# Output projection of an attention layer: two products of 384 and 192 columns per head written as three of 192

**Profile.** How to read it: one execution, slowest core, us unless ns; L and a number is a source line. 1 busy time by engine, 2 the same in 40 slices (tenths; PEclk the granted TensorE clock), 3 DMA queues, 4 the chain that set the end, 5 groups by cost and what they waited for, 6 DMA issues and landing times. The chain is left out here.

```text
span 1807.3 us, 35135 instructions
## 1 busy us (share of the span) xinstructions
PE 1651.0 (91%) x11986; PEld 1587.1 (88%) x11986; DVE 1246.5 (69%) x3748; ACT 937.3 (52%) x1912; POOL 678.2 (38%) x664
## 2 busy tenths in 40 slices
PE   7999799999999999999999999999998628888885
PEld 6999689999999999999999999999998628777874
DVE  5678356777777777777777777777777746665663
ACT  1345345555555555555555655555554515554553
POOL 0345112133322233333232333323233225887787
PEclk9999899999999999999999999999999859998997
DMA  5965321242222322222222222222214235776775
GB/s 221 330 203 182 91 53 41 57 141 73 68 59 55 78 75 63 69 69 60 53 78 75 63 69 69 64 52 75 76 55 111 78 105 106 123 125 111 115 125 70
DMA packets 199830, 170.98 MB, mean 95 GB/s; under 512 B 88414, under 2 KB 186952, under 8 KB 198984
## 3 DMA queue, kind: packets, MB, share of 16 engines
q1 hardware_dynamic: 162104, 126.12, 25.7%
q0 software_dynamic: 28512, 33.33, 10.7%
q10 hardware_dynamic: 9040, 9.29, 1.7%
HBM read 92.32 MB, written 70.52 MB: 90 GB/s over the span
## 5 line engine op out<-in xcount | busy, mean ns | idle before, releaser
L1755 POOL DMA_INDIRECT out<-m_ys,m_pl x152 | 239.1, 1573 | 86.3 <-issue 43.3
L1013 ACT ACTIVATE qk<-fr 128x384 f32<-128x384 f32 x276 | 135.1, 492 | 140.8 <-PE fr L805 140.7
L1178 POOL DMA_INDIRECT m_pay<-pz,idx x138 | 136.8, 992 | 141.4 <-issue 137.9
L1157 POOL TENSOR_TENSOR rstd<-ve,mhalf 128x3 f32<-128x3 f32 x46 | 41.3, 898 | 390.1 <-DVE ve L115 390.1
L497 PE MATMUL acc<-wk,xb 128*128 128x194 f32 x784 | 144.4, 339 | 6.0 <-DMA xb<-in_xw 3.7
L857 PE MATMUL bk<-wo,o_hi 96*128 96x384 f32 x483 | 142.8, 359 | 0.0
L844 PEld LDWEIGHTS bk<-bd,v 128*96 128x96 f32 x1104 | 130.3, 166 | 11.3 <-DVE bd L1261 6.3
L1474 DVE SCALAR_TENSOR_TENSOR logit<-lg,pos 32x256 f32<-32x256 f32 x276 | 115.8, 420 | 35.0 <-DMA pos<-rel_d 20.5
L844 PE MATMUL bk<-bd,v 128*96 128x128 f32 x1104 | 134.3, 276 | 6.0 <-DVE bd L1261 6.0
L899 PE MATMUL bk<-lin,hT 128*128 128x192 f32 x828 | 138.4, 326 | 0.8 <-ACT hT L1017 0.8
L497 PEld LDWEIGHTS acc<-wk,xb 128*128 128x128 f32 x784 | 132.1, 195 | 7.1 <-DMA xb<-in_xw 4.1
(11 more groups left out here) (312 smaller groups left out, 4911.8 us busy)
## 6 DMA issues: line engine op xcount, KB each, us to landing
xb<-in_xw SPq DMA_DIRECT2D x49, 512.0 KB, 4.1
m_pl<-m_pay SPq DMA_DIRECT2D x152, 130.0 KB, 2.5
rel_d<-relp SPq DMA_DIRECT2D x69, 252.0 KB
qk<-qk SPq DMA_DIRECT2D x276, 48.0 KB, 1.9
pos<-rel_d SPq DMA_DIRECT2D x69, 128.0 KB, 4.9
h<-hs SPq DMA_DIRECT2D x23, 288.0 KB, 3.9
hres<-hs SPq DMA_DIRECT2D x23, 288.0 KB, 3.2
out<-hres SPq DMA_DIRECT2D x23, 288.0 KB, 3.0
```

Of the source, the lines that this page charges most:

```text
L1013: act.activation(out, inp, func, **kw).then_inc(front_free, 1)
L1178: pool.indirect_dma_start(pay[:, :], bass.IndirectOffsetOnAxis(ap=idx[:, t, slot:slot + 1], axis=0), pz[:, u, t, :], None).then_inc(scat, 16)
L1755: pool.indirect_dma_start(out[:, :], bass.IndirectOffsetOnAxis(ap=pl[:, n % PL, IDX:IDX + 1].bitcast(U32), axis=0), ys[:, n % YS, :], None ...
```

**Starting point.**

| what | value |
|---|---|
| median of 3 runs | 1806.36 us (1805.59 to 1807.44) |
| profiled execution, its own time | 1809.23 us |
| its span in the trace | 1807.3 us |
| PE busy | 1651.0 us (91%), 11986 products |
| weight loads of PE busy (beside the products) | 1587.1 us (88%) |
| DVE busy | 1246.5 us (69%) |
| ACT busy | 937.3 us (52%) |
| POOL busy | 678.2 us (38%) |
| mean granted clock of PE | 0.96 |

**Reference program.**

```python
o = jnp.einsum('bhqk,bhka->bhqa', probs, v)          # 8 heads of 96
attn_out = jnp.einsum('bhta,haf->tbf', o, w_o)       # 192 columns out
x = _layer_norm(src + attn_out, ln1_g, ln1_b)
```

**Change tried.** For each head the product of `o_hi` with 384 columns is written as two of 192 columns, and all three products go to columns 0 to 191 of the bank. DVE then adds the residual in one addition. The semaphore `half_done` is no longer raised or waited for.

```diff
@@ out_proj (PE)
-                    pe.matmul(bank[:, 0:2 * D], o_hi[:, t, 0, :], wo[:, 0, :], start=True, stop=False)
-                    pe.matmul(bank[:, 0:D], o_lo[:, t, 0, :], wo[:, 0, 0:D], start=False, stop=False)
-                    for hd in range(1, HEADS):
+                    for hd in range(HEADS):
+                        pe.matmul(bank[:, 0:D], o_hi[:, t, hd, :], wo[:, hd, 0:D], start=(hd == 0), stop=False)
                         pe.matmul(bank[:, 0:D], o_lo[:, t, hd, :], wo[:, hd, 0:D], start=False, stop=False)
-                        m = pe.matmul(bank[:, 0:2 * D], o_hi[:, t, hd, :], wo[:, hd, :], start=False,
+                        m = pe.matmul(bank[:, 0:D], o_hi[:, t, hd, :], wo[:, hd, D:], start=False,
                                       stop=(hd == HEADS - 1))
                     m.then_inc(acc_done, 1)
@@ add_norm (DVE)
                     dve.wait_ge(acc_done, s * 6 + base + t + 1)
-                    if use == "proj":
-
-                        dve.tensor_tensor(y[:, t, :], bank[:, D:2 * D], other(t), ALU.add).then_inc(half_done, 1)
-                        dve.wait_ge(half_done, s * TILES + t + 1)
-                        ins = dve.tensor_tensor(y[:, t, :], bank[:, 0:D], y[:, t, :], ALU.add)
-                    else:
-                        ins = dve.tensor_tensor(y[:, t, :], bank[:, 0:D], other(t), ALU.add)
-                    ins.then_inc(acc_free, 1)
+                    dve.tensor_tensor(y[:, t, :], bank[:, 0:D], other(t), ALU.add).then_inc(acc_free, 1)
```

**After the run.** Change in run time: +1.4%.

The kernel with the change takes 1831.99 us (median of 6 runs, 1827.19 to 1836.0); the kernel before takes 1806.43 us (6 runs). The ratio is 1.0141, with a 95% interval of 1.0125 to 1.0156: slower by 25.6 us.

The account below looks back on a forecast made before the run. The prediction took TensorE to bound the kernel: a third weight load adds 0.045 us per head, 23.8 us over 528 heads, and VectorE's saved additions count nothing; 1806.4 + 24 = 1830 us, range 1819 to 1837 us.

Parts of the forecast that it names:

- PE bounds the kernel where the change acts: Output projection, 300 to 1300 us: TensorE is busy 994.60 of 1000 us at clock 1.00, and VectorE waits for it.
- A narrow product holds PE for 0.11 us because of its load, not its columns: Output projection: loading weights takes 0.11 us, so three 192-column products take 0.33 us per head, 0.045 us more.
- The sum: Output projection: 0.045 us more in each of 528 heads gives 23.8 us; 1806.4 + 24 = 1830 us.
- The addition that DVE (VectorE) loses counts for nothing: After the projection: 69 additions of 128x192 and a wait go, beside the path that sets the end; counted as nothing.
- The rival: Output projection: load hides behind 192 columns, three products take 0.27 us per head, about 1798 us; faster given 0.08.
- the microsecond that the prediction allowed for in the last pass: Last pass, where no front work fills PE: VectorE's removed additions and wait might save a microsecond.

**Why the prediction was right.**

The kernel became slower, from 1806.43 to 1831.99 us (ratio 1.0141, interval 1.0125 to 1.0156), because TensorE (PE), which is full in this part, now issues three weight loads of 128 columns per head instead of two. Each load takes 0.11 us. Before, one of the two lay hidden behind a product of 384 columns (0.175 us); now all three products, of 192 columns each, are too narrow to hide one, and a head takes 0.337 us instead of 0.289 us. With two of the three loads cut to 64 weight columns, the same number of products and the same 192 columns in each, the kernel took 1808.8 us, which is the time before the change.

- **PE bounds the kernel where the change acts.** Right. From 300 to 1300 us PE is busy 994.60 us before and 995.36 us after. One pass through the output projection, 24 heads, grew by 1.16 us, of which the products of the projection are 1.15 us.
- **A narrow product holds PE for 0.11 us because of its load, not its columns.** Right. The step was taken from two weight loads around a product of 192 columns, which start 0.11 us apart, and from products of 16 and 32 columns, which start as far apart. The starts of the products themselves would have given 0.09 us behind 192 columns and 0.19 to 0.20 us behind 384 in the kernel before, so the step hung on reading the loads. It was tested from both sides. With the columns of two products halved and the loads kept, a pass at full clock took 53.80 and 53.79 us, as with all columns (53.80 us). With the loads of two products halved and the columns kept, two of the three distances fell to 0.089 us in the mean and the pass to 52.70 us (52.64 us before the change). The Trainium skill, page "TensorE: Matmul & The Clock Gate", section "LDWEIGHTS (loading the stationary operand)", gives the time of a load in ns as the number of weight columns over 1.2; 107 ns for 128 columns is an estimate from it. The trace agrees, with 0.111 us from start to start.
- **The sum: 0.285 us a head becomes 0.33 us, 0.045 us in each of the 528 heads of the 22 passes in which PE is full, 23.8 us.** Right in kind and slightly small. Averaged over the 552 heads of the two traces it is 0.289 and 0.337 us, 0.048 us more; 528 x 0.048 = 25.3 us, and 25.6 us were measured. The forecast of 1830 us rested on distances read to a hundredth, which it put at some 10 us either way; that it came within 2 us is in part luck.
- **The addition that DVE (VectorE) loses counts for nothing.** Right, within a few us. With the change on DVE alone the kernel took 1806.88 us (ratio 0.9992, 0.9977 to 1.0006); with the change on PE alone, and both additions back, 1834.12 us (ratio 1.0141, as the whole change). DVE's wait for the projection from 300 to 1300 us was 33.3 us before and 58.9 us after; with the change on PE alone it was 51.6 us and with that on DVE alone 40.8 us, so most of the growth is PE's longer products.
- **The rival: the load hides behind 192 columns, three products take 0.09 us each, and the time is 1798 us.** It did not come true. Starts 0.09 us apart behind a product of 192 columns with the full load do stand in the trace before, but there the product of 384 columns comes next and is followed after 0.19 to 0.20 us, so the pair still takes 0.285 us. In a stream of such products alone the distance was 0.111 us; it stayed at 0.09 us only where two of the three loads were cut to 64 weight columns.
- Not settled: whether the shorter work of DVE gained the microsecond that the prediction allowed for in the last pass, where PE has no front work. From the first product of that pass to the end the traces show 406.9 us before and 407.3 us after, so no gain is seen, but the granted clock changes there and no run isolates it.

**What to carry to other kernels.**

Where PE is full, count weight loads as well as columns. In these traces a product cost about the longer of the two: 0.11 us with a load of 128 weight columns and 192 columns or fewer, 0.175 us with 384 columns, 0.09 us with a load of 64 and 192 columns. Splitting a wide product into narrow ones repeats the load (here 0.048 us more for each of 552 heads). Work taken from an engine that waits for the full one bought nothing here; look at which engine ends the other's wait before trading work between them. A product's own record (0.27 us long here) doesn't give its cost; the distance of starts does, summed over a whole head where widths alternate.

**What was not expected of the hardware.**

Streaming fewer columns made the kernel slower. With two of three products cut from 192 to 96 columns and the loads kept, PE's granted clock fell from 1.00 to 0.50, that is from 2.4 to 1.2 GHz, in most passes, for 10 to 14 us each. PE was not idle before: it was busy 12.00 of 12 us from 690 to 702 us, first with wider products and then, from 698.60 us, with these; the clock fell between 702 and 704 us. In the passes from 591.01 and 644.81 us the same products ran without a fall, so what else decides it is not shown. The run took 1941.17 us, 109 us more than with all columns. At the half clock the starts of a head lay further apart too: 0.64 us a head (703.25 to 703.89 us) against 0.33 us at the full clock, and the weight loads started 0.21 us apart (703.38, 703.59, 703.81 us) instead of 0.11 us: the load slowed down with the clock. In the kernel after, with 192 columns in every product, the clock stayed at 1.00 from 300 to 1300 us.

The timeline of the halved kernel behind the fall:

```profile
703.25 0.49 PE L854 MATMUL bk<-wo,o_hi 96*128 96x192 f32 x1
703.54 0.34 PE L855 MATMUL bk<-wo,o_lo 96*128 96x96 f32 x1
703.68 0.41 PE L856 MATMUL bk<-wo,o_hi 96*128 96x96 f32 x1
703.89 0.49 PE L854 MATMUL bk<-wo,o_hi 96*128 96x192 f32 x1
```
